# Squared lengths of the recurrent stage in eight groups of four, behind all tiles of the output product

### Which function is being tuned?

```python
def l2norm(x, eps=1e-06):
    return x * jax.lax.rsqrt(jnp.sum(x * x, axis=-1, keepdims=True) + eps)

def step(S, inp):
    qt, kt, vt, gt, bt = inp
    S = S * jnp.exp(gt)[..., None, None]
    mem = jnp.einsum('bhk,bhkv->bhv', kt, S)
    delta = (vt - mem) * bt[..., None]
    S = S + jnp.einsum('bhk,bhv->bhkv', kt, delta)
    o = jnp.einsum('bhk,bhkv->bhv', qt * scale, S)
    return (S, o)
...
# q = l2norm(...), k = l2norm(...): here the squared lengths are needed
# behind the recurrence: norm and gate of o, then o @ Wo
```

### Which lines change?

The function now takes eight parts of two matmuls (four instructions) in place of four parts of four. The first four parts, those of q, go behind the tiles of the first half of the output product, the others, those of k, behind the tiles of the second half. The matmuls, their operands and their order among themselves stay the same. Ahead of the loop over the turns, where two pairs are prepared, all eight parts run one after the other as before.

```diff
-            def lengths(p, quarter):
+            def lengths(p, part):
 
                 u = lengths_of(p)
-                t, first = quarter // 2, 4 * (quarter % 2)
+                t, first = part // 4, 2 * (part % 4)
                 need(pe, "squared", 2 * p + t + 1)
-                if quarter == 0:
+                if part == 0:
                     need(pe, "pj_freed", u - 1)
-                for n in range(first, first + 4):
+                for n in range(first, first + 2):
                     o = n * 4 + 2 * t
                     last = nc.tensor.matmul(PJ[:, u % 2, o:o + 2], (sq, sk)[t][:, n * P:(n + 1) * P], head_sel[:], start=True, stop=True)
-                if quarter == 3:
+                if part == 7:
                     last.then_inc(s["pj_filled"], 1)
...
-            for quarter in range(4):
-                lengths(0, quarter)
+            for part in range(8):
+                lengths(0, part)
...
-            for quarter in range(4):
-                lengths(1, quarter)
+            for part in range(8):
+                lengths(1, part)
...
                 out_proj(i, 0, (lambda k: lengths(j + 1, k)) if far else None)
-                out_proj(i, 1)
+                out_proj(i, 1, (lambda k: lengths(j + 1, 4 + k)) if far else None)
```

### What did one profiled run look like?

One profiled execution on the slowest core, in us unless ns is written; L12 is line 12 of the kernel. 1 busy time (PEld: TensorE's weight loads), 2 busy tenths in 40 slices (PEclk: granted clock), 3 DMA queues, 4 the chain that ended last, 5 costly groups with the idle time before them and its releaser, 6 DMA issues. The chain is left out here.

```text
span 2002.2 us, 43091 instructions
## 1 busy us (share of the span) xinstructions
PE 1688.4 (84%) x18212; PEld 1378.3 (69%) x18212; DVE 1158.7 (58%) x1699; ACT 876.8 (44%) x1097; POOL 794.6 (40%) x939
## 2 busy tenths in 40 slices
PE   3674899999999998627899999999999999984934
PEld 2453577777777776525788888888888888883722
DVE  3323677777777774314465656666655566633487
ACT  2222245455454554023455455554545555432325
POOL 0001477768778675034433343334444333221000
PEclk9766699999999999858789999999999999996966
DMA  1113312112121110001111111111111111111010
GB/s 58 51 42 67 60 34 58 42 39 54 41 58 42 39 34 2 0 18 22 29 25 33 27 32 32 29 33 33 34 31 23 27 33 33 23 19 44 1 55 21
DMA packets 245110, 68.97 MB, mean 34 GB/s; under 512 B 217596, under 2 KB 240956, under 8 KB 244924
## 3 DMA queue, kind: packets, MB, share of 16 engines
q1 hardware_dynamic: 244924, 66.28, 15.9%
HBM read 39.75 MB, written 7.34 MB: 24 GB/s over the span
## 5 line engine op out<-in xcount | busy, mean ns | idle before, releaser
L854 DVE TENSOR_REDUCE a_chunk_max<-a_ps_r 128x1 f32<-128x402 f32 x512 | 287.4, 575 | 125.5 <-PE a_ps_r L673 114.9
L1741 DVE SCALAR_TENSOR_TENSOR d_conv<-d_pj,d_taps,d_conv 128x496 f32<-128x496 f32 (+5 forms) x384 | 279.2, 731 | 122.9 <-ACT d_conv L1585 113.8
L811 ACT ACTIVATE a_probs<-a_ps_s 128x1024 f32<-128x1024 f32 (+1 forms) x208 | 213.4, 1026 | 260.9 <-PE a_ps_s L701 251.2
L618 POOL TENSOR_TENSOR a_probs_lo<-a_probs 128x1024 bf16<-128x1024 f32 x128 | 241.2, 1894 | 70.3 <-ACT a_probs L811 70.0
L673 PE MATMUL a_ps_r<-a_k_both,a_q_twice 128*128 128x402 f32 x512 | 205.5, 408 | 30.0 <-DVE a_chunk_max L854 18.7
L700 PE MATMUL a_ps_s<-a_q_twice,a_k_both 128*128 128x512 f32 (+1 forms) x416 | 176.7, 425 | 0.0
L1476 PE MATMUL d_r<-d_raw_o,d_ot 96*128 96x256 f32 x512 | 165.6, 478 | 0.4 <-ACT d_ot L1647 0.4
L701 PE MATMUL a_ps_s<-a_q_max,a_k_hi 72*128 72x512 f32 (+1 forms) x416 | 165.4, 398 | 0.0
L717 PE MATMUL a_ps_acc<-a_v_hi,a_probs 128*128 128x65 bf16 (+1 forms) x1664 | 152.8, 195 | 0.8 <-ACT a_probs L811 0.7
L718 PE MATMUL a_ps_acc<-a_v_lo,a_probs 128*128 128x64 bf16 (+1 forms) x1664 | 150.6, 194 | 0.0
L673 PEld LDWEIGHTS a_ps_r<-a_k_both,a_q_twice 128*128 128x128 f32 x512 | 100.5, 196 | 65.4 <-DVE a_chunk_max L854 31.8
(11 more groups left out here) (346 smaller groups left out, 4009.0 us busy)
## 6 DMA issues: line engine op xcount, KB each, us to landing
a_q_twice<-q_split SPq DMA_DIRECT2D x32, 256.0 KB, 5.8
a_k_hi<-a_k_both SPq DMA_DIRECT2D x16, 400.2 KB, 3.9
a_kv<-in_ctx_dram SPq DMA_DIRECT2D x16, 384.0 KB
a_q_max<-q_split SPq DMA_DIRECT2D x16, 256.0 KB, 3.4
inv_back<-d_inv_both SPq DMA_DIRECT2D x16, 256.0 KB, 2.0
d_x_both<-inv_back SPq DMA_DIRECT2D x128, 32.0 KB, 2.4
d_raw_v<-in_L_attn_Wv_dram SPq DMA_DIRECT2D x16, 192.0 KB, 2.6
d_raw_g<-in_L_attn_Wg_dram SPq DMA_DIRECT2D x16, 192.0 KB, 2.6
```

The costliest lines, as they stand in the source:

```text
L618: nc.gpsimd.tensor_tensor(probs_lo[0:w, g % LO_RING, :], probs[0:w, g % RING, :], upper[0:w, g % RING, :], ALU.subtract).then_inc(s["lo_po ...
L811: nc.scalar.activation(probs[0:width(k), g % RING, :], ps_s[g % 2][0:width(k), :], ACT.Exp).then_inc(s["exp_done"], 1)
L854: nc.vector.tensor_reduce(chunk_max[:, rows, c:c + 1], bank[:, 0:MC], AX_X, ALU.max).then_inc(freed[u % 2], 1)
L1741: ins = nc.vector.scalar_tensor_tensor(out=dst, in0=src[:, :, 0:T - d], scalar=taps[0:rows, t, TAPS - 1 - d:TAPS - d], in1=dst, op0=ALU.mu ...
```

### How fast was the old version?

| what | value |
|---|---|
| median of 3 runs | 2008.43 us (2005.3 to 2009.88) |
| the profiled execution, its own time | 2004.67 us |
| span of that execution in the profile | 2002.2 us |
| TensorE busy, of the span | 1688.4 us (84%) |
| VectorE busy | 1158.7 us (58%) |
| ScalarE busy | 876.8 us (44%) |
| GpSimd busy | 794.6 us (40%) |
| mean granted TensorE clock | 0.886 |

### Faster or slower?

New time over old: 1.0082, so slower.

The changed kernel takes 2023.16 us (median of 7 runs, 2012.69 to 2031.93), the kernel before, on the same chips, 2005.72 us (7 runs, 2000.0 to 2009.88). The ratio is 1.0082 with an interval of 1.0054 to 1.0111: slower, by some 17 us. The profiled execution is the slowest of the seven (2031.93 us, span 2029.9 us), so its trace shows the mechanism and somewhat more than the loss of a median execution; the medians give the size.

The account below looks back on a forecast made before the run. TensorE was taken to set the pace in the recurrent stage (busy 682 of 700 us, clock 0.92). 45 us gained less 7 to 14 us lost left 31 to 38 us, so about 1972 us, range 1953 to 2016 us.

Parts of the forecast that it names:

- 3.2 us gained in each of 14 turns: Output product at each turn's end: with the clock held, 12.3 us becomes 9.1 us; 45 us over 14 turns.
- 0.5 to 1 us lost again: Behind the output product: GpSimd's decay product and lengths read before the bank-freeing second addition cost 7 to 14 us in all.
- the thinner mixture would hold the clock in the output product: Output product: half as much sparse work behind each dense tile keeps TensorE's clock from falling to 0.50; 3.2 us per turn.
- My sum: Output product from 1235.80 to 1248.12 us: seven tiles and three groups at full clock, 7 x 0.95 + 3 x 0.81 = 9.1 us.
- The other side that I named: Thinner mixture still drops the clock, recovering later in the next turn's work: 35 us more, 2043 us; slower had chance 0.22.
- The part that GpSimd would keep back: VectorE's weighing waits for GpSimd's decay product whatever TensorE's clock; part of the 0.5 to 1 us lost per turn.

### Why was the prediction wrong?

I had forecast 1972 us, from 3.2 us gained in each of 14 turns and 0.5 to 1 us lost again; the time rose from 2005.7 to 2023.2 us.

**The main cause.** VectorE reads the squared lengths ahead of its second addition to the total, and that addition frees the PSUM bank that the next turn's first product writes. In the kernel before the lengths were complete half an output product earlier, so this order cost nothing (0.37 us of idle time per turn). In the changed kernel they are complete only behind the last tile. TensorE then stood still for 1.5 us in six of 14 turns, for 3.3 us in seven and for 1.05 us in the last, and in this idle time, or within 1.2 us behind it, its clock fell to 0.50, in each of the 14 turns, so that the recurrence took 2.9 us more and upwards. With these two steps of VectorE exchanged, and TensorE's program left as it is, the changed kernel took 1969.3 us, the clock was 1.00 from 1000 to 1747 us, and there was no idle time ahead of the recurrence. Putting 2.2 us of idle time back there, by one wait of TensorE and nothing else, made it 2009.8 us.

**That the thinner mixture would hold the clock in the output product: right.** The tiles and their lengths ran at 1.00 in each turn and took 10.2 us in place of 14.0 us. I had put the gain at 3.2 us a turn; the tiles' span fell by 3.8 us, and with the last group behind the last tile that is about 3.4 us up to the next matmuls. (My sum began at the second tile; counted so, it is 3.3 us.)

**That 0.5 to 1 us per turn would be lost behind it: this step failed, twice.** I named the right place, the second addition behind the lengths, but sized it as a chain of short instructions; TensorE's idle time there grew by 1.1 us in the one kind of turn and by 2.9 us in the other. First, one of the four (0.16 us before) now starts together with a GpSimd product of 1.9 us, and in seven of 14 turns it lasts as long as that product, 1.95 us. With this instruction alone moved behind the addition the kernel took 2001.6 us, so it stands for some 22 us. Second, and this was not in the sum at all, I counted idle time at its own length and took the clock to hold behind the product as well. With that instruction moved, 1.44 us of idle time was left, and in 11 of 13 turns the clock fell with it; the work after it, 8.2 us at full clock, then takes 11 us and more. By the medians this cost 32 us in 14 turns, 2.3 us each. The fall is the cost and not the idle time: the two turns in which the clock held took 52.2 us with the same 1.44 us, against 52.06 us in the kernel with the addition first, which has no idle time there, and the others 55.1 us or more.

**The other side that I named, at 2043 us, came with the wrong cause.** I had the thin mixture itself letting the clock fall, and the fall reaching into the next turn's work. The fall did reach there, but the mixture alone does not bring it: with the same matmuls in the same order and no idle time behind them the clock was 1.00 from 1000 to 1747 us.

**The part that GpSimd would keep back: right.** With the addition first TensorE waits 1.38 us for the product behind the solve, at the end of the chain from GpSimd's decay product, so that 1.2 us of the gain is lost there (9.4 us from the first product of the recurrence, in place of 8.2 us), somewhat more than my 0.5 to 1 us. The turn gains 2.5 us (54.6 to 52.06 us), and the kernel 36 us in its 14 turns. So the forecast of 1972 us is the time of the change with its consumer put in order, and not of the change as it was made.

**Not a matter of the order alone.** The kernel before with the same exchange on VectorE took 2004.7 us, no different from without it: there the clock falls within the product whatever VectorE does.

**The account of a turn of the changed kernel.** In the profiled execution a turn has gained 3.4 us when the product and its lengths are done. It then loses 1.1 or 2.9 us by idle time, and 2.9 to 3.8 us by the clock in the recurrence. So the change moved the clock's fall behind the product and did not remove it. The fall takes back about what the product gained, and with the idle time on top the turns are 0.6 to 3.3 us longer than before. Had the clock held, the shorter idle time would have been taken up almost whole by a wait later in the turn, as the two turns of 52.2 us show; the longer one is more than that later wait of 1.38 us can take up.

What stays open is why line 1759 is slow in some turns and quick in others, and how many slow turns a median execution has: the profiled one is the slowest of the seven, whose times spread over 19 us.

### What carries over to other kernels?

When work is spread so that its last piece ends later, look at who reads the result, and at what stands behind that reader in the same engine's program: here four short instructions held back the addition that frees a bank. On TensorE, price an idle time by what the clock does behind it, not by its length: in this stage the same 1.44 us cost 0.15 us in a turn in which the clock held and some 3 us in one in which it fell. A clock gain and the removal of a wait may each be worth nothing alone (1.0082 and 0.9996) and 1.7% together.

### What did the runs show of the hardware that was not expected?

- The clock's fall can come after the idle time that goes with it. In the kernel with the addition first and TensorE's wait put back, with 2.18 us of idle time (TensorE last busy at about 1195 us) the clock was still 1.00 up to 1199.2 us, 2 us into the following work, and then 0.50. The granted clock of a stretch therefore says little about that stretch alone. The Trainium skill, "TensorE: Matmul & The Clock Gate", Part 1 (what is actually happening), has the throttled state as the default that activity releases; the traces agree that there are two levels, 0.50 and 1.00, and no other value stands in them, but which of the two is the default no run here shows.
- The length of an idle time does not tell whether the clock falls. Behind the product with its lengths 1.44 us went with a fall in 11 of 13 turns. With the addition first, 1.38 us ahead of the product behind the solve went with none in 13 turns. Near the stage's end, 1.40 us behind an output product without any lengths was followed by a fall in each of the seven traces, 0.4 to 0.9 us after it in three of them and 2.7 to 3.6 us in the others. So a fall does not need the thin mixture ahead of it, and what decides no run here takes apart.
- Line 1759 works on 16 numbers per partition in 0.16 us, and took 1.95 us beside a GpSimd product; the product of the factor, line 1758, which took 0.17 us alone, took 1.73 us beside the same GpSimd product when it came 0.21 us after that one's start. In both the end lies at the GpSimd product's end (1199.49 and 1199.46 us, 1186.00 and 1185.97 us). The Trainium skill, "GPSIMD Engine Reference", section Key points, says that GpSimd shares its SBUF interfaces with VectorE and contends with instructions in a two-port mode or with two SBUF inputs; line 1758 has two SBUF inputs, and the trace agrees with this reading. In which mode line 1759 runs, no run here shows. Nor do the starts tell the slow turns from the quick ones: line 1759 starts about 0.01 us ahead of the GpSimd product in a turn of either kind (1197.54 against 1197.55 us in a slow turn, 1313.16 against 1313.17 us in a quick one). In the kernel before it starts as close to a GpSimd product in 13 of 14 turns (in 12 of them line 1232, 1.01 us) and was quick in all.
